# Loading x in three pieces, and starting the grid's first broadcast inside the recurrence

**Trace summary.** One profiled execution on the slowest core, in us unless ns is written; L12 is line 12 of the kernel. 1 busy time (PEld: TensorE's weight loads), 2 busy tenths in 40 slices (PEclk: granted clock), 3 DMA queues, 4 the chain that ended last, 5 costly groups with the idle time before them and its releaser, 6 DMA issues.

```text
span 192.6 us, 18758 instructions
## 1 busy us (share of the span) xinstructions
PE 173.9 (90%) x8075; PEld 122.1 (63%) x8075; DVE 145.0 (75%) x787; ACT 130.3 (68%) x579; POOL 132.0 (69%) x348
## 2 busy tenths in 40 slices
PE   7839799999999999999999999999999989998820
PEld 7627567666667676667666766766766756655610
DVE  1416588788888888888888888888888885317995
ACT  3423578778888887788888888878878879433310
POOL 2724266888888887888888888877767771615483
PEclk9987999999999999999999999999999999999995
DMA  6843020011003000300030020004600000000014
GB/s 126 344 188 116 12 104 2 0 54 56 0 2 111 0 0 3 109 0 0 3 109 0 2 79 31 0 3 142 184 0 2 0 2 5 2 3 0 0 54 163
DMA packets 4792, 9.69 MB, mean 50 GB/s; under 512 B 1048, under 2 KB 2976, under 8 KB 4768
## 3 DMA queue, kind: packets, MB, share of 16 engines
q1 hardware_dynamic: 3760, 8.76, 14.3%
q10 hardware_dynamic: 1008, 0.68, 1.1%
HBM read 8.36 MB, written 1.08 MB: 49 GB/s over the span
## 4 chain that ended last, share of the span: by engine, by line
PE 58%; DVE 23%; issue 7%; ACT 4%; POOL 4%; DMA 2%; SPq 0%; DVEq 0%; POOLq 0%
PE p_x L502 20%; PE p_x L494 15%; PE p_gru L520 8%; PE p_gru L514 7%; DVE p_x L928 6%; PE p_x L613 3%; DVE q L936 3%; ACT t_full L374 3%; DVE p_x L912 3%; DVE base L915 3%; DMA xT<-in_x_dram 2%; DVE p_x L930 2%; PE p_x L529 2%; PE p_gru L642 1%; DVE st L1090 1%
## 5 line engine op out<-in xcount | busy, mean ns | idle before, releaser
L502 PEld LDWEIGHTS p_x<-t_full,coup 128*32 128x32 f32 x4096 | 47.8, 112 | 29.7 <-ACT t_full L374 28.1
L502 PE MATMUL p_x<-t_full,coup 128*32 128x32 f32 x4096 | 60.7, 199 | 2.6 <-issue 1.1
L374 ACT ACTIVATE t_full<-p_x 128x64 f32<-128x64 f32 x127 | 28.4, 224 | 30.0 <-DVE p_x L928 25.3
L494 PE MATMUL p_x<-z,onto 128*32 128x64 f32 x1024 | 42.3, 230 | 0.8 <-POOL z L720 0.7
L494 PE MATMUL p_x<-q,onto 128*32 128x64 f32 x1536 | 42.2, 220 | 0.0
L514 PE MATMUL p_gru<-wih,x 128*32 128x192 f32 x528 | 36.2, 333 | 4.1 <-issue 3.2
L520 PE MATMUL p_gru<-whh,hT 128*32 128x192 f32 x528 | 36.7, 339 | 0.4 <-DVE hT L978 0.3
L329 ACT ACTIVATE dist<-ixb,kon 128x256 f32<-128x256 f32 x64 | 31.8, 501 | 0.1
L494 PEld LDWEIGHTS p_x<-q,onto 128*32 128x32 f32 x1536 | 31.8, 111 | 0.0
L928 DVE SCALAR_TENSOR_TENSOR p_x<-p_x,g 128x64 f32<-128x64 f32 x96 | 21.5, 224 | 12.3 <-PE p_x L502 8.0
L375 ACT ACTIVATE p_x<-p_x 128x64 f32<-128x64 f32 x127 | 27.7, 218 | 0.0
(11 more groups left out here) (111 smaller groups left out, 300.8 us busy)
## 6 DMA issues: line engine op xcount, KB each, us to landing
ixb<-grid_scratch SPq DMA_DIRECT2D x8, 512.0 KB, 3.7
xT<-in_x_dram SPq DMA_DIRECT2D x1, 928.0 KB, 9.5
wih<-in_w_ih_dram SPq DMA_DIRECT2D x1, 768.0 KB, 5.9
whh<-in_w_hh_dram SPq DMA_DIRECT2D x1, 768.0 KB, 7.5
out_dram<-drv SPq DMA_DIRECT2D x4, 128.0 KB, 1.7
out_dram<-drv ACTq DMA_DIRECT2D x4, 128.0 KB, 1.7
coup<-in_coup_t_dram SPq DMA_DIRECT2D x1, 256.0 KB, 3.0
wkT<-in_wk_t_dram SPq DMA_DIRECT2D x1, 256.0 KB, 4.2
```

Of the source, the lines that this page charges most:

```text
L374: nc.scalar.activation(t_full[:, :], src, ACT.Tanh).then_inc(t_ready, 1)
L494: nc.tensor.matmul(bank[s][32 * j:32 * j + 32, :], onto[:, ONTO.index((s, k)), 32 * j:32 * j + 32], source, start=first, stop=False, skip_ ...
L502: ins = nc.tensor.matmul(bank[s][32 * j:32 * j + 32, 32 * rnn:32 * rnn + 32], coup[:, rm, P * rnn + 32 * j:P * rnn + 32 * j + 32], t_full[ ...
```

**Starting point.**

- median of 3 runs: 194.92 us (194.09 to 195.7)
- profiled execution's own time: 194.44 us
- its span: 192.6 us
- TensorE matmul busy: 173.9 us (90%)
- VectorE, ScalarE, GpSimd busy: 145.0, 130.3, 132.0 us
- mean granted TensorE clock: 0.978
- granted clock, 0 to 10, 10 to 20, 20 to 30 us: 1.00, 0.83, 1.00
- instruction queues, both: 24 packets, 0.25 MB

**Task.**

```python
x = x + _L0_cond_ref(cond, cond, x, coupling, bias)          # RK4: 4 stages per step, each tanh(q) @ coupling.T
x = x + _L1_cond_ref(cond, x, W_ih, W_hh, b_ih, b_hh)        # GRU cell over the steps
x = x + _L2_cond_ref(x, cond, 1, 1)                          # ix = (grid + 1) * 0.5 * (L - 1); w0 * x[i0] + w1 * x[i1]
x = x + _L3_cond_ref(x, 1, rms_w, cond, Wk, Wo, gamma, beta) # block attention, layer norm
```

**Change tried.** The head's load of x ends at step 9 instead of step 31. Steps 10 to 17 (256 KB) are loaded once the first stage of step 1 has written its q (`q_kept` at 5), the first broadcast of the grid goes out once the third stage of step 1 has (`q_kept` at 7), and steps 18 to 31 (448 KB) are loaded at the end of step 3 (`q_kept` at 16). GpSimd waits for each piece before it makes the first drive term from it.

```diff
-            sp.dma_start(xT[:, FIRST:T, :], x[:, FIRST:T, :]).then_inc(ld_x, 16)
+            sp.dma_start(xT[:, FIRST:MIDDLE, :], x[:, FIRST:MIDDLE, :]).then_inc(ld_x, 16)
 
             sp.wait_ge(grid_ready, 1)
             sp.dma_start(scratch.rearrange("b (q f) -> (b q) f", f=64), gridx[:, :]).then_inc(grid_out, 16)
             sp.wait_ge(grid_out, 16)
             flat = scratch.rearrange("b n -> (b n)")
+            sp.wait_ge(q_kept, 5)
+            sp.dma_start(xT[:, MIDDLE:MIDDLE + CHUNK, :], x[:, MIDDLE:MIDDLE + CHUNK, :]).then_inc(ld_chunk, 16)
             for h in range(8):
                 seg = B * N // 8
-                if h:
-
-                    sp.wait_ge(q_kept, 4 * (4 * h - 2))
+                sp.wait_ge(q_kept, 4 * (4 * h - 2) if h else 7)
                 sp.dma_start(ixb[:, seg * h:seg * (h + 1)],
                              flat[seg * h:seg * (h + 1)].partition_broadcast(P)).then_inc(ld_ix[h], 16)
+                if h == 0:
+
+                    sp.wait_ge(q_kept, 16)
+                    sp.dma_start(xT[:, MIDDLE + CHUNK:T, :], x[:, MIDDLE + CHUNK:T, :]).then_inc(ld_rest, 16)
...
                 chunk, piece = divmod(t - 2, CHUNK)
                 first = MIDDLE + CHUNK * chunk
+                if piece == 0 and chunk < 2:
+                    pool.wait_ge(ld_rest if chunk else ld_chunk, 16)
                 if first < T:
                     drive(first, min(first + CHUNK, T), piece // R, piece % R)
```

More of the change, by code:

```diff
@@ L204, in build @@
         ld_grid, ld_ih, ld_hh, ld_bias, ld_att, ld_kb = sem("ld_grid"), sem("ld_ih"), sem("ld_hh"), sem("ld_bias"), sem("ld_att"), sem("ld_kb")
-        ld_first, ld_x = sem("ld_first"), sem("ld_x")
+        ld_first, ld_x, ld_chunk, ld_rest = sem("ld_first"), sem("ld_x"), sem("ld_chunk"), sem("ld_rest")
         ld_ix = [sem(f"ld_ix{h}") for h in range(8)]
```

**Estimate beforehand.** The recurrence was taken as one serial chain from about 8 us, carrying early stalls to the end. Terms 1.3 + 0.3 + 0.2 = 1.8 us out of 194.92 gave 193.1 us, range 191.8 to 195.0 us.

**Effect.** Change in run time: -1.3%.

The kernel after took 192.92 us (median of 20 runs, 192.08 to 193.84), the kernel before in the same comparison 195.71 us (193.82 to 197.7). The ratio is 0.9868, 95% interval 0.9846 to 0.989: about 2.6 us less. The ratio is taken over fast executions alone; the two medians differ by 2.79 us. The profiled execution after took 192.97 us, its span is 191.2 us.

What follows compares the result with a forecast made beforehand.

Steps and rivals of the forecast that it cites:

- The step that named the wait: TensorE's early pauses, 3.17 us from 10.26 us and 1.11 us from 19.90 us, wait for no semaphore: read as instruction fetches.
- The size of the first term: First stall, from 10.26 us: 704 KB less in the burst brings the fetch 1.0 to 1.7 us earlier; 1.3 us in the sum.
- The opposite case: First stall is the fetch's own latency and stays; 256 KB piece and broadcast delay next fetches about a microsecond: 196 us.
- The broadcast: The first broadcast, 512 KB from 13.6 us, leaves the stretch before the second stall (19.90 us): may give 0.3 us.
- The clock: Less idling keeps the granted clock, 0.83 between 10 and 20 us, somewhat higher: 0.2 us.
- What comes back: Moved loads are off the path: broadcast lands near 26 us, its reader starts at 29.2 us; x pieces have microseconds to spare.

**Why the prediction was right, and where its sum was not.**

**The main cause.** TensorE fetches its loop's code while it runs the first pass, in pieces that travel on the DMA engines with the loads. In the kernel before, the 928 KB of x in the head hold up the first piece: TensorE stands still for 3.17 us from 10.26 us. With 224 KB there it waited 1.96 us; in a second pair of traces it was 2.78 us before and 1.41 us after. Everything in the recurrence starts later by what this costs, and nothing gives it back: from the end of the last such wait to the end of the span took 171.4 to 171.7 us in all eight traces (the two kernels, each traced twice, and four variants). When 704 KB that nobody reads were put back behind the short load of x, the time was nearly that of before again, ratio 0.998 (0.995 to 1.001), where the change gives 0.9868. So it is the traffic, not that x lands sooner.

**The step that named the wait: right.** The prediction read a pause that waits for no semaphore, with packets of the instruction queue around it, as a code fetch. In all eight traces the first pause ends 2.4 to 2.6 us behind such a packet, and every such pause stands behind the 234th, the 359th or the 485th matmul, whatever is loaded: places in the code, 125 and 126 matmuls apart. What the prediction added, that the first stall ends as x lands, was a coincidence. Before, both are at 13.4 us; after, x is in at 11.5 us and the pause ends at 12.61 us; with 1,408 KB of filler the pause ended at 14.71 us, ahead of the last filler's landing at about 15 us.

**The size of the first term: right on average.** Of an estimated 2.1 us of traffic it expected the fetch to come 1.0 to 1.7 us earlier, since a fetch has a latency of its own. The waits were 1.21 and 1.37 us shorter in the two pairs of traces. Their ends, which is what the chain feels, came 0.82 and 1.63 us earlier, because TensorE reached the place 0.39 us later in one pair and 0.27 us earlier in the other: the first pair is below the range, the mean of the two, 1.2 us, in it. That not every byte counts was also right: a second filler of 704 KB moved the packet by only 0.2 us. The opposite case, that the stall is the fetch's own latency and doesn't shrink, fell with the shorter waits; 1.41 to 1.96 us of waiting stay all the same.

**The broadcast: right in sign, wrong in place and size.** The prediction gave 0.3 us to a shorter last wait, from 19.90 us. That wait is as long as before (1.11 us before, 1.06 after). What the move does, as far as one trace and the times show it, is clear the way for the second piece of code. With x split but the first broadcast left early, the second piece came 2.4 us behind the end of the first wait instead of 1.1, TensorE waited another 2.13 us, and only 0.4% was left (ratio 0.996, 0.9925 to 0.9994). Moved alone, the broadcast gave 0.4% too (0.9958, 0.993 to 0.9986). The whole change gives 1.3%, more than the 0.8% of the two together, though by no more than the noise of such a sum: the split brings the second fetch forward into the broadcast, and the move takes the broadcast away. In the second pair of traces, where the second piece wasn't late in either kernel, the 1.63 us gained at the end of the first wait are 1.64 us at the end of the last: there the move adds nothing.

**The clock: a small term, as forecast.** In the first trace of the kernel before, the granted clock was 0.50 (1.2 GHz) from about 13.5 to 16.9 us, behind the pause, in the second trace 1.00. The first pauses ended 0.12 us apart, the last ones 0.36 us: about 0.24 us where the clock falls, for 0.2 us forecast. Most of what the slow clock costs there is hidden, because at full clock TensorE waits for the next piece instead (1.03 us in the second trace).

**What comes back: off the path, as forecast.** The broadcast is in by 25.7 us at the latest, its reader starts at 27.8 us. The other half of the opposite case, that the later loads hold up the next pieces of code, didn't show: the 256 KB piece goes out at 17.2 us, when the third packet moves (17.3 us), and its data follow from 18 us on.

**Luck, and what stays open.** The forecast was 193.1 us, 1.8 us of gain, and a little more weight on a change within 1% than on one beyond; measured were 192.92 us, 2.6 us and 1.3%. That the time itself came out within 0.2 us is luck: the forecast counted from 194.92 us, a median of three runs, and the kernel before took 195.71 us in the comparison, so a base that was 0.8 us low made up for a gain that was 0.8 us too small. The two traced pairs differ by 1.4 and 1.7 us in span, near the forecast's sum. The traced executions of the kernel before took 194.44 and 193.99 us, near the low end of its 193.82 to 197.7 us; those of the kernel after, 192.97 and 192.33 us, lie within 192.08 to 193.84 us. So about 1 us of the gain lies in executions of the kernel before that no trace shows. The mean granted clock alone doesn't explain it: at 0.979, executions of that kernel had spans from 192.2 to 194.5 us. A second fetch that runs into the broadcast would do that: in both traces of before its packet came at 14.5 us, just as the broadcast's data began, and moving the broadcast alone gained 0.8 us in time without a shorter span than the second trace of before (192.3 and 192.2 us). That is argued, not shown.

**What to carry to other kernels.**

A wait for "issue" on an engine that enters a long loop for the first time may be its code on the way: look whether it stands behind the same instruction in every trace, for packets of the instruction queues ahead of the wait's end, and for the loads that move beside them. Loads that nobody needs yet are best taken out of that stretch, all of them: take one out and the next fetch can come forward into one that did less harm before. Bytes saved in a head are worth less than their transfer time, and a pair of traces can show less than the medians if one kernel varies more.

**What the runs showed of the hardware that was not expected.**

- A code packet of 16 KB keeps its DMA engine for about 0.95 us (29.7% of 16 engines' 0.2 us), and TensorE goes on only 2.3 to 2.6 us behind the packet's start, in every trace. Without data in the way the next packet followed 1.1 to 1.3 us after TensorE had gone on, so this first pass went at about 3.6 us for each piece (10.1, 13.7 and 17.3 us after).
- The granted clock fell to 0.50 in or behind first waits of 3.17, 3.99 and 4.15 us, and behind a second wait of 2.13 us that followed one of 1.32 us, but not behind first waits of 2.78 us, in two traces. The Trainium skill, "TensorE: Matmul & The Clock Gate", section "What's actually happening", says that the clock follows how busy the array has lately been; the traces agree that it falls behind idling.
